# Whole-tile input loads, a layer norm on two engines, and a third in_proj tile in the first stage of a recurrent layer

**Profiler page.** The page is one execution under the profiler, slowest core; times in us unless marked ns, Lnnn a source line. Parts: engine busy times, 40 slices in busy tenths (PEclk is TensorE's granted clock), DMA queues, the critical chain, the costliest instruction groups (busy, mean ns, idle before and its releaser), DMA issues.

```text
span 2191.1 us, 41020 instructions; the slowest of 8 cores (2179.3 to 2191.1 us)
## 1 busy us (share of the span) xinstructions
PE 2032.5 (93%) x16512; PEld 994.4 (45%) x16512; DVE 922.7 (42%) x816; ACT 575.9 (26%) x855; POOL 139.7 (6%) x268
## 2 busy tenths in 40 slices
PE   2579999999999997899999999999999997799898
PEld 1345555555555553344444444444444443344333
DVE  6757777777777777322101220022101220045455
ACT  3444444444444443212112221112112220100000
POOL 0000000000000000121001110011001111000000
PEclk8789999999999998999999999999999999899988
DMA  9611111111111111595304551255304558247776
GB/s 217 160 38 35 34 39 38 35 39 54 34 39 38 34 39 45 105 151 82 54 27 70 77 77 32 42 77 77 61 27 63 77 77 160 68 129 205 221 210 198
DMA packets 92297, 180.05 MB, mean 82 GB/s; under 512 B 12626, under 2 KB 39506, under 8 KB 89938
## 3 DMA queue, kind: packets, MB, share of 16 engines
q0 software_dynamic: 38016, 69.22, 21.9%
q1 hardware_dynamic: 54100, 108.22, 17.0%
HBM read 201.51 MB, written 45.09 MB: 113 GB/s over the span
## 4 chain that ended last, share of the span: by engine, by line
PE 80%; DMA 7%; SPq 5%; DVE 3%; issue 3%; ACT 2%; DVEq 0%; ACTq 0%; POOL 0%; POOLq 0%
PE ps_g L589 30%; PE ps_g L460 20%; PE ps_g L599 14%; PE ps_y L497 5%; DMA out<-xo 3%; SPq L364 3%; PE ps_g L612 3%; DMA wsl<-g_dr 2%; PE ps_y L542 2%; PE ps_t L477 2%; PE ps_y L535 2%; PE ps_y L491 2%; SPq L393 1%; ACT xnt L673 1%; DMA xin<-x 1%
## 5 line engine op out<-in xcount | busy, mean ns | idle before, releaser
L589 PE MATMUL ps_g<-xnt,wsl 128*128 128x512 bf16 x3072 | 666.0, 380 | 6.8 <-DMA wsl<-wgr 5.2
L460 PE MATMUL ps_g<-xnt,wsl 128*128 128x512 bf16 x2048 | 490.1, 386 | 13.6 <-ACT xnt L673 10.3
L888 DVE SCALAR_TENSOR_TENSOR hid<-ps_g,pack_sb,gat 128x512 bf16<-128x512 f32 x192 | 144.1, 751 | 774.0 <-PE ps_g L589 774.0
L589 PEld LDWEIGHTS ps_g<-xnt,wsl 128*128 128x128 bf16 x3072 | 300.8, 98 | 371.1 <-issue 10.9
L768 DVE TENSOR_TENSOR tsb<-ps_t,pbf_sb 128x2048 bf16<-128x2048 f32 x128 | 293.1, 2290 | 196.7 <-PE ps_t L477 195.4
L599 PE MATMUL ps_g<-wd,hid 128*128 128x512 bf16 x1536 | 334.9, 381 | 29.7 <-ACT gst L712 25.0
L460 PEld LDWEIGHTS ps_g<-xnt,wsl 128*128 128x128 bf16 x2048 | 191.5, 99 | 225.0 <-issue 39.1
L703 ACT ACTIVATE gat<-ps_g,pack_sb 128x512 bf16<-128x512 f32 x192 | 132.0, 688 | 526.5 <-PE ps_g L589 526.5
L612 PE MATMUL ps_g<-xnt 128*128 128x512 bf16 x1024 | 234.8, 394 | 21.1 <-DVE eac L900 21.1
L599 PEld LDWEIGHTS ps_g<-wd,hid 128*128 128x128 bf16 x1536 | 150.6, 98 | 214.0 <-issue 35.4
L612 PEld LDWEIGHTS ps_g<-xnt 128*128 128x128 bf16 x1024 | 102.7, 101 | 152.9 <-issue 40.8
(11 more groups left out here) (57 smaller groups left out, 952.4 us busy)
## 6 DMA issues: line engine op xcount, KB each, us to landing
wsl<-wgr POOLq DMA_DIRECT2D x96, 256.0 KB, 4.1
wsl<-wur POOLq DMA_DIRECT2D x96, 256.0 KB, 4.0
xin<-x SPq DMA_DIRECT2D x128, 128.0 KB, 4.2
xg_dr<-yt SPq DMA_DIRECT2D x16, 1024.0 KB, 3.9
xnt<-xg_dr SPq DMA_DIRECT2D x8, 2048.0 KB, 13.3
xo<-x SPq DMA_DIRECT2D x128, 128.0 KB, 3.3
out<-xo SPq DMA_DIRECT2D x128, 128.0 KB, 3.0
wsl<-winr POOLq DMA_DIRECT2D x32, 256.0 KB, 4.1
```

The source lines that it names most:

```text
L460: ins = e.matmul(ps[:, :], w[:, 128 * k:128 * (k + 1)], xnt[:, TOK * k + 512 * p:TOK * k + 512 * (p + 1)], start=(k == 0), stop=(k == NK - 1))
L589: ins = e.matmul(ps[:, :], w[:, 128 * k:128 * (k + 1)], xnt[:, lo:lo + 512], start=(k == 0), stop=(k == NK - 1))
L888: e.scalar_tensor_tensor(hid[:, 1024 * mh + 512 * p:1024 * mh + 512 * (p + 1)], ps_g[no[key] % 2][:, :], cns[:, 2:3], gat[:, lo:lo + 512], ...
```

**Starting point.**

| what | before |
|---|---|
| time, median of 3 runs (lowest to highest) | 2194.01 us (2191.81 to 2195.33) |
| the profiled execution: its time / span of its slowest core | 2192.98 us / 2191.1 us |
| spans of the eight cores | 2179.3 to 2191.1 us |
| busy: TensorE, VectorE, ScalarE, GpSimd | 2032.5, 922.7, 575.9, 139.7 us |
| TensorE busy in 0 to 40, 40 to 80, 80 to 160 us | 7.28, 23.60, 52.72 us |
| granted TensorE clock in these | 1.00, 0.75, 0.79 |
| DMA moved in these | 233, 173, 81 GB/s |
| TensorE busy in 160 to 800 us | at least 99.6% of each 80 us |
| TensorE busy in 820 to 830 us | 2.43 us |
| xin loads: number, size, median from issue to landing | 128, 128 KB, 4.2 us |

**Task.**

```python
xn = layernorm(x)                                   # x: 16 x 2048 x 1024
x1, x2 = split(xn @ in_proj_w.T + in_proj_b)        # 2048 channels each
u = silu(causal_conv4(x1) + conv_b)                 # along time, per channel
h = exp(dt * A) * h + dt * B * u_t ; y_t = sum(h * C)   # 16 states per channel, 2048 steps
s = (y * silu(x2)) @ out_proj_w.T + out_proj_b
g = silu((silu(xn @ w_gate) * (xn @ w_up)) @ w_down)    # int weights scaled by 1/127
return x + s * g
```

**Change tried.** Each x tile is loaded by one DMA of 512 KB in place of four of 128 KB. A partition now holds token 4c + r where it held 32r + c, and ScalarE restores the order when it copies the transposed tile out. There are eight buffers. Layer norm of the even tiles stays on VectorE (x minus mean, times rstd); that of the odd tiles goes to ScalarE (rstd times x, plus a bias of minus mean times rstd). Statistics run one group of four tiles ahead, and the transposes of the next group are put between the in_proj of this one. x1 of channel tile 2 is computed in the first stage too, so the fillers of stages 0 to 12 hold x1 of tile i + 3, and stages 13, 14 and 15 have x2 alone. The diag matrices, `f_sb` and `w_sb` of channel tile 0 and the two rows of `cb2` go from VectorE to GpSimd; the store of `e_dr` goes from SyncE's queue to ScalarE's, and the first two loads of `e_sb` and those of `cbf` go to GpSimd's. In tensor_program the first Toeplitz product moves behind the first convolution.

```diff
 def fillers(i):
-    if i + 2 < NI:
-        both = [("x1", i + 2, p) for p in range(NP)] + x2
+    if i + 3 < NI:
+        both = [("x1", i + 3, p) for p in range(NP)] + x2
...
+    x_steps = x.rearrange("b (k t) d -> (b k) t d", t=L)
-        x1h = sbuf(ea, "x1h", [128, 2 * BPC * XH], BF16)
+        x1h = sbuf(ea, "x1h", [128, 3 * BPC * XH], BF16)
-        xin = sbuf(ep, "xin", [128, 6 * 1024], F32)
+        xin = sbuf(ep, "xin", [128, 8 * 1024], F32)
...
 # sync_program
             def load_x(q):
-                if q >= 6:
-                    e.wait_ge(xn_done, q - 5)
-                for r in range(4):
-                    e.dma_start(out=xin[32 * r:32 * r + 32, 1024 * (q % 6):1024 * (q % 6 + 1)],
-                                in_=x_rows[4 * q + r]).then_inc(x_in[q % 6], 16)
-
-            for q in range(6):
-                load_x(q)
-            for r in (0, 32):
-                e.dma_start(out=cbf[r:r + 1, :], in_=cbrow[0:1, :]).then_inc(cbf_in, 16)
-            e.wait_ge(e_done, 1)
-            e.dma_start(out=e_dr[:, :], in_=pr[:]).then_inc(e_out, 16)
-            for q in range(6, 12):
-                load_x(q)
-            e.wait_ge(e_out, 16)
+                if q >= 8:
+                    e.wait_ge(xn_act if q % 2 else xn_dve, (q - 8) // 2 + 1)
+                e.dma_start(out=xin[:, 1024 * (q % 8):1024 * (q % 8 + 1)],
+                            in_=x_steps[:, 4 * q:4 * q + 4, :]).then_inc(x_in[q % 8], 16)
...
-            load_e(0)
-            load_e(1)
-            for q in range(12, NQ):
+            for q in range(NQ):
                 load_x(q)
 # gpsimd_program
+            for w in range(4):
+                load_slab(w)
+            e.wait_ge(pack_in, 32)
+            # diag of channel tiles 0 and 1: tensor_tensor of 512 columns each
...
+            e.wait_ge(e_out, 16)
+            for i in range(2):
+                e.dma_start(out=e_sb[:, 16 * NE * i:16 * NE * (i + 1)],
+                            in_=e_dr[:, 16 * NE * i:16 * NE * (i + 1)]).then_inc(e_first[i], 16)
...
+            # f_sb, w_sb of channel tile 0 and the rows of cb2, as VectorE made them
...
-            for w in range(first + 4):
+            for w in range(4, first + 4):
                 load_slab(w)
 # tensor_program
-            for q in range(NQ):
+            def xn_transpose(q):
                 ps = ring_free(("xn", q)).bitcast(BF16)
-                e.wait_ge(xn_done, q + 1)
+                e.wait_ge(xn_act if q % 2 else xn_dve, q // 2 + 1)
...
-                if q % 4 == 3:
-                    in_proj(("x1", 0, q // 4))
-                    in_proj(("x1", 1, q // 4))
+            for q in range(5):
+                xn_transpose(q)
+            for b in range(8):
+                for k, key in enumerate((("x1", 0, b), ("x1", 1, b), ("x1", 2, b))):
+                    in_proj(key)
+                    if b < 7:
+                        xn_transpose(4 * b + 5 + k)
+                if b < 6:
+                    xn_transpose(4 * b + 8)
 # scalar_program
+            def ln_scale(q):
+                e.wait_ge(nmr_done, q // 4 + 1)
+                if q >= 4:
+                    e.wait_ge(ring_done, q - 3)
+                e.activation(xnb[:, 1024 * (q % 4):1024 * (q % 4 + 1)], xin[:, 1024 * (q % 8):1024 * (q % 8 + 1)],
+                             AF.Identity, bias=nmr[:, q:q + 1], scale=rst[:, q:q + 1]).then_inc(xn_act, 1)
+
+            def xn_evac(q):
+                e.wait_ge(ring_done, q + 1)
+                e.activation(xnt_v[:, :, 128 * q:128 * (q + 1)].rearrange("p k (r c) -> p k r c", r=4),
+                             bank(("xn", q)).bitcast(BF16).rearrange("p (k c r) -> p k r c", k=NK, r=4),
+                             AF.Identity).then_inc(ring_act, 1)
...
+            rstd(0)
+            e.wait_ge(e_done, 1)
+            e.dma_start(out=e_dr[:, :], in_=pr[:]).then_inc(e_out, 16)
+            ln_scale(1)
+            ln_scale(3)
+            rstd(1)
+            for q in range(4):
+                xn_evac(q)
+            for b in range(8):
+                if b < 6:
+                    rstd(b + 2)
+                if b < 7:
+                    ln_scale(4 * b + 5)
+                    xn_evac(4 * b + 4)
+                for k, key in enumerate((("x1", 0, b), ("x1", 1, b), ("x1", 2, b))):
+                    in_proj(key)
+                    if b < 7:
+                        if k == 0:
+                            ln_scale(4 * b + 7)
+                        xn_evac(4 * b + 5 + k)
 # vector_program
+            for q in range(4):
+                ln_stats(q)
             for b in range(8):
-                for q in range(4 * b, 4 * b + 4):
-                    ln_stats(q)
...
-                for q in range(4 * b, 4 * b + 4):
-                    ln_apply(q)
+                if b < 7:
+                    for q in range(4 * b + 4, 4 * b + 8):
+                        ln_stats(q)
+                ln_shift(b)
+                ln_apply(4 * b)
+                ln_apply(4 * b + 2)
+                if b == 0:
+                    make_cb()
```

More of the change, by code:

```diff
@@ L59, in gemm_order @@
         yield ("x1", 1, p)
+        yield ("x1", 2, p)
     for i in range(NI):
@@ L108, in slab_order @@
     yield ("x1", 1)
+    yield ("x1", 2)
     for i in range(NI):
-        if i + 2 < NI:
-            yield ("x1", i + 2)
+        if i + 3 < NI:
+            yield ("x1", i + 3)
         yield ("x2", i)
@@ L184, in build_nc @@
         pr = sbuf(ep, "pr", [128, NI * 16 * NE], F32)
-        cbf = sbuf(ep, "cbf", [128, DI], F32)
+        cbf = pr[:, 0:DI]
+        nmr = sbuf(ep, "nmr", [128, NQ], F32)
+        lnv = sbuf(ep, "lnv", [128, NQ], F32)
         bst = sbuf(ep, "bst", [128, 12 * 4], F32)
         mv = sbuf(ep, "mv", [128, 2 * NQ], F32)
-        lnv = sbuf(ep, "lnv", [128, NQ], F32)
         rst = sbuf(ep, "rst", [128, NQ], F32)
         ep.close()
-        vm = sbuf(ea, "vm", [128, 2 * 4096], BF16)
         tsb = sbuf(ea, "tsb", [128, 2 * 2048], BF16)
@@ L195, in build_nc @@
         sx2 = sbuf(ea, "sx2", [128, TOK], BF16)
+        vm = sbuf(ea, "vm", [128, 2 * 4096], BF16)
         y_sb = sbuf(ea, "y_sb", [128, 2 * TOK], BF16)
@@ L216, in build_nc @@
         cbf_in = sem("cbf_in")
-        x_in = [sem("x_in%d" % k) for k in range(6)]
+        x_in = [sem("x_in%d" % k) for k in range(8)]
         exp_done = sem("exp_done")
@@ L228, in build_nc @@
         log_done = sem("log_done")
+        e_first = [sem("e_first%d" % k) for k in range(2)]
         rst_done = sem("rst_done")
-        xn_done = sem("xn_done")
+        nmr_done = sem("nmr_done")
+        xn_dve = sem("xn_dve")
+        xn_act = sem("xn_act")
         gemm_done = sem("gemm_done")
@@ L302, in x1_of @@
         def x1_of(i):
-            lo = BPC * XH * (i % 2)
+            lo = BPC * XH * (i % 3)
             return x1h[:, lo:lo + BPC * XH]
@@ L416, in load_slab @@
                 e.dma_start(out=slab(w), in_=src).then_inc(slab_in[w % 4], 16)
+            for w in range(4):
+                load_slab(w)
+            e.wait_ge(pack_in, 32)
+            for i in range(2):
+                e.tensor_tensor(diag[:, 512 * i:512 * (i + 1)].rearrange("p (k d) -> p k d", k=4),
+                                idm.unsqueeze(1).broadcast_to([128, 4, 128]),
+                                packed["convws"][:, 4 * i:4 * i + 4].unsqueeze(2).broadcast_to([128, 4, 128]),
+                                ALU.mult).then_inc(diag_done, 1)
+            e.wait_ge(e_out, 16)
+            for i in range(2):
+                e.dma_start(out=e_sb[:, 16 * NE * i:16 * NE * (i + 1)],
+                            in_=e_dr[:, 16 * NE * i:16 * NE * (i + 1)]).then_inc(e_first[i], 16)
+            for r in (0, 32):
+                e.dma_start(out=cbf[r:r + 1, :], in_=cbrow[0:1, :]).then_inc(cbf_in, 16)
+            e.wait_ge(cb_done, 5)
+            e.wait_ge(e_first[0], 16)
+            e.tensor_tensor(f_sb[:, :].rearrange("p (g q a) -> p g q a", g=16, q=2),
+                            cbm[:, 0:32].rearrange("p (g q) -> p g q", q=2).unsqueeze(3).broadcast_to([128, 16, 2, 8]),
+                            e_of(0)[:, :, 0:8].unsqueeze(2).broadcast_to([128, 16, 2, 8]),
+                            ALU.mult).then_inc(f_done, 1)
+            e.tensor_tensor(w_sb[:, 0:2048].rearrange("p (g a b) -> p g a b", g=16, a=8),
+                            e_of(0)[:, :, 7::-1].unsqueeze(3).broadcast_to([128, 16, 8, 16]),
+                            e_of(0)[:, :, NE - 1:7:-1].unsqueeze(2).broadcast_to([128, 16, 8, 16]),
+                            ALU.mult).then_inc(w_done, 1)
+            e.wait_ge(w_done, 1)
+            e.wait_ge(cb2_done, 1)
+            e.wait_ge(cbf_in, 32)
+            e.tensor_copy(cb2[0:1, :], cbf[0:1, :]).then_inc(cb2_done, 1)
+            e.wait_ge(cb2_done, 2)
+            e.tensor_copy(cb2[32:33, :], cbf[32:33, :]).then_inc(cb2_done, 1)
+            e.wait_ge(cb2_done, 3)
```

(78 more changed lines are left out.)

**Estimate beforehand.** Before the first convolution a loop of loading, layer norm and transposes was the bound, afterwards an almost always busy TensorE. 2194 - 23 (first stage) - 2 (stage 13) = about 2169 us, range 2152 to 2188.

**Effect.** New time over old: 1.0136, so slower.

The changed kernel took 2226.28 us (median of 4 executions, 2214.96 to 2229.8), beside 2194.67 us (2191.81 to 2196.77) for the kernel before: a ratio of 1.0136 with a 95% interval of 1.0097 to 1.0175, slower by about 32 us.

The account below looks back on a forecast made before the run.

Parts of the forecast that it names:

- the first stage, which was to end at 116 us: Before the first convolution: group 0 transposed near 28 us, seven periods of 11.5 us, tail of 8 us; 23 us earlier.
- strongest way to slower: First stage: TensorE stays at the low clock, about 14 us a group, end near 141 us, 2200 us; chance of slower 0.05.
- Eight buffers and the moved store would remove the wait of 11.59 us: First stage, after the first four tiles: buffers needing no wait and the store on ScalarE's queue remove about 11.59 us.
- A period of 11.5 us a group: First stage: load landing, statistics, rstd and shift, layer norms, one evacuation and in_proj take about 11.5 us, against about 13.
- A tail of 8 us after the last group: End of the first stage: 8 us follow the seven periods, so that the stage ends near 116 us.
- The third in_proj mostly fits into idle time: First stage: its 64 matmuls, 14.5 us at full clock, mostly fit into TensorE's idle time there.
- Stage 13 gives back little: Stage 13 loses the third in_proj but stalls on gating like the last two stages; 2 us credited, not 14.5.

**Why the prediction was wrong.**

The forecast was 2169 us, 25 us faster; measured was 2226.28 us, 32 us slower. Two causes add up to the 57 us between them: some 22 to 24 us are a lower clock of TensorE, and the other 33 or so come with the first stage, which was to end at 116 us and ended at 143 to 149 us where no core had that clock.

- **The main part of the measured 32 us is a lower clock, some 22 to 24 us of it.** In every one of the four executions at least one pair of neighbouring cores had a mean clock of 0.960 to 0.966. In the execution with a trace these cores were granted 0.81 of the clock for 159 to 161 us, which is neither of TensorE's two levels (0.50 and 1.00, 1.2 and 2.4 GHz). One such stretch cost a core 26 to 30 us, and the kernel's time is that of its slowest core: in the profiled execution the cores without it ended at 2191.6 and 2197.6 us, those with it at 2210.0 to 2228.2 us. The same kernel run ten times later, with no stretch, was slower by only 0.34% (0.24 to 0.45%), 7.7 us between the medians, and by 0.45% with zeros for x. The forecast had no such term. Its strongest way to slower was a first stage at the half clock that ends near 141 us, for 2200 us. The stretch is another thing: another level, and on two cores only after 900 us. The half clock was there in part (0.73 to 0.88 granted between 40 and 110 us on core 7), so that where the stage's loop went through TensorE, one in_proj and a tile's transposes took 4.4 us rather than 2.2. But it was not what held the stage: with the same instructions in another order it ended at 116 to 118 us, and the clock was 1.00 from 80 to 110 us.
- **Eight buffers and the moved store would remove the wait of 11.59 us: this did not happen.** The second group's tiles came without a wait, but before that group was normalised the chain now waited 7.62 us for a load of the third, and its first layer norms came at 49.7 us rather than 44.5. Eight buffers are two groups, but VectorE took the statistics of the next group before it normalised the present one, and ScalarE waited for the statistics of the group after. A load thus waited for a layer norm that waited for the load before it. This is the step of the forecast that failed: the order of the waits was read as if norm and statistics of different groups did not hang together.
- **A period of 11.5 us a group was 13.1 to 14.4 us.** I took the landing of a quarter tile, 4.2 us, the statistics of one tile, and what was left, about 1 us, for TensorE. In its last turns the chain shows a load of 6.3 to 6.5 us and the statistics of about three tiles, 4 us or more, since the tiles of a group land together; in two earlier turns a load of 5 to 6 us and 4.4 us of TensorE. Turning round the order of statistics and layer norm alone brought the first convolution from 143 to 149 us down to 116 to 118, and the kernel to 0.9896 of the one before. Without the loads after the first eight it was 110 us and 2168 us. So the loop is shown to be where the expected gain went.
- **A tail of 8 us after the last group: near right, 9.6 us.** The forecast let the first group be transposed near 28 us, the eighth seven periods of 11.5 us later, near 108 us, and the convolution start 8 us behind it. On core 7, whose first stage had no stretch, the first group was transposed from 30 to 34 us, since the statistics of eight tiles came ahead of it. The second group began 17 us later, at 50.7 us, the seventh at 118.9 us, and the last tile at 134.9 us; the convolution followed at 144.5 us. So the first turn and the period carry the miss of some 28 us, and not the tail.
- **The third in_proj mostly fits into idle time: right, for the new order.** In one session the first convolution started at 139.5 to 144.6 us on the eight cores of the changed kernel without it and at 141.9 to 145.1 us with it (and zeros for the normalised x): about 3 us later at the median, for 14.5 us of work. Put alone into the old order most of it did not fit: the first convolution came 12 us later at the median than in the kernel before, and the kernel took 0.45% longer.
- **Stage 13 gives back little: right.** I credited 2 us. From the first to the last gating (VectorE's product of a channel tile's scan output with silu(x2)) cores 2 and 3, which had no stretch, took 686.8 and 686.0 us after and 688.2 and 687.2 us before, about 1 us, with three stalls of about 10 us in place of two.

Without the stretches, then, the sum is a first gating some 9 us later (213.9 to 219.9 us on the eight cores of the later run, 205.2 to 210.5 us before), about 1 us back in the scan stages, and 7 to 10 us in the time of the kernel; the forecast was 25 us less. The parts were worth it: with the order turned the first convolution starts where the forecast had it, and the kernel is 1.04% faster than before, 21 us.

What stays open is what brings the stretch. By the mean clocks it came in four of four executions of the first session and in none of ten later ones of the same kernel, and not in its version with zeros, so neither the change nor the data is shown to bring it. The later runs were on two chips, and on which chip the first ones ran is not recorded, so that chip and session cannot be told apart. The kernel before is not free of lower clocks either: in three of its later executions, on both of these chips, two pairs of cores had mean clocks of 0.93 to 0.96 and it took 2246 to 2257 us; no trace shows where in the span they fell.

**What to carry to other kernels.**

A number of buffers is a depth of prefetch only as long as nothing that frees a buffer waits for a later load: follow the in-order queue of each engine from the release of a buffer back to a load before counting buffers. When all cores do the same work and their spans spread, look at the clock of each core before explaining the difference by the schedule, and run the kernel again in another session; here three quarters of the measured loss was not there the next time. And the end of a stage is the sum of its first turn, its period and its tail: check each of the three against the trace, since here the tail was nearly as forecast and the other two were not.

**What the runs showed of the hardware.**

A third level of TensorE's clock, 0.81, appeared on pairs of neighbouring cores for 159 to 161 us. It set in 5 to 6 us after the clock had risen from 0.50 to 1.00 (cores 6 and 7: from 923 and 924 us, then 929 us), on four cores in the first stage and on two under dense products, and ended under an unchanged load.

The Trainium skill, "TensorE: Matmul & The Clock Gate", Part 1, tells of a peak-current limiter that takes a whole die to 13/16 of the clock, 81.2%, and holds it while the load lasts. The level agrees with the trace's 0.81; the extent there does not: two cores of a die had it while the two others stood at 1.00, and from 1090 us on the same dense products ran at 1.00 again. Six executions without a trace, of three kernels with the kernel before among them, come nearer to the page: all four cores of one die had mean clocks of 0.81 to 0.86, those of the other die 0.97 to 0.98, and the time was 2468 to 2534 us. The page also says that zero operands don't trip the limiter; the version with zeros had no stretch, but ten later executions with real data had none either, so that is not tested here.

A load of 512 KB landed 7.0 us after its issue (median), four of 128 KB each in 4.2 us; with 3.2 loads under way at a time rather than 1.7, 512 KB took 10.0 us.
